# Stationary operands of fp32r matmuls moved to six different places modulo 512 bytes

## The chip, the cores and the metric

The kernel runs on one core of one Trainium2 chip. The metric is the device time of one execution in microseconds, from several runs on the same chip; the profile is of one further execution. Engines are named as in the profile: PE is TensorE's matmuls, PEld its weight loads, DVE is VectorE, ACT is ScalarE, POOL is GpSimd and SP is SyncE, which issues most DMAs.

## The reference, cut to what matters

The input x has the shape (4, 1024, 1024). Its last axis is eight groups of 128, and each group has its own small feed-forward network; then comes a layer norm with a scale and a shift computed from a condition vector, a silu, and a full 1024 by 1024 projection that is added to x.

```python
xr = x.reshape(B, T, 8, 128)
h = gelu(einsum('btel,elf->btef', xr, W1) + b1)          # 128 -> 512, per group
y = einsum('btef,efl->btel', h, W2) + b2                 # 512 -> 128, per group
eo = silu(emb) @ emb_W + emb_b
scale, shift = split(eo[:, None, :], 2, axis=-1)
hn = layernorm(y.reshape(B, T, 1024), ln_g, ln_b) * (1 + scale) + shift
out = x + silu(hn) @ out_W + out_b
```

## The kernel before

**Three products for one.** Every large product is made in fp32r, the fast form of fp32 on TensorE. Each operand is split into a high part (a rounding cast) and a low part (operand minus high part), and a product is the sum of three matmuls: high with high, low with high, high with low. A matmul holds one operand still (the stationary one, 128 x 128 words, 512 bytes in each partition) and streams the other past it (the moving one, 512 columns, 2,048 bytes in each partition). Each matmul is preceded on TensorE by its own load of the stationary operand (LDWEIGHTS); 3,096 matmuls are of this form.

**First phase, lines 782 and 798.** The work is cut into 32 items (a group g and a block t of 1,024 tokens), each of four chunks of 128 hidden features. For chunk m, `first(m)` (L782) does six matmuls: stationary are 128 columns of W1's high or low part, moving are the halves of xT_hi or xT_lo. `second(m)` (L798) does six matmuls: stationary are 128 columns of W2's parts, moving are the halves of g_hi or g_lo, gelu's result. `first` runs two chunks ahead of `second`. The very first chunk has its own matmuls (L842). The weights of a group lie in one of four slots, slot g % 4, each of four rows of 512 words: W1 high, W1 low, W2 high, W2 low. An item has 48 matmuls and each slot serves 8 items, so 384 matmuls draw on each slot. DVE fills a slot in `split_raw` (L529 casts, L531 subtracts), one item or more ahead.

**Embedding, line 809.** During item 9, `embed` multiplies the condition vector by emb_W in plain fp32: stationary are 32 columns of cond_silu for chunk k = 0 to 7, moving are 512 columns of emb_raw. Chunk k of cond_silu begins at 128 k bytes from a multiple of 512.

**Second phase, lines 820 and 876.** The normalised activations are made for 16 pairs of 128-token blocks. ACT and DVE bring pair p through the norm and silu, ACT rounds it into s_hi[p % 2] (L424), DVE subtracts into s_lo[p % 2] (L660). `project(q, g)` (L820) then does six matmuls for block q and group g: here the silu parts are stationary (128 words of them) and the halves of oW_hi or oW_lo, the split out_W, are moving. The last block is done in pieces of 512, 256 and 256 columns (L876, 72 matmuls). So 768 matmuls draw on the buffers of parity 0 and about as many on those of parity 1. DVE adds each finished block to x (`finish`, L729; the last one L756), and SP stores it.

**Order and queues.** The order on each engine is written out by hand, with semaphores between engines. SP issues the loads and stores in order; POOL does two reductions over partitions for each pair and adds the bias rows.

**Where things lie.** All tiles are placed by hand with `at(name, shape, offset)`. The base is 33 x 512 bytes; the region R0, in which the weight slots, xT, gelu's parts, silu's parts and the residual rows lie, begins at 182 x 512. Before the change the stationary operands W, s_hi and s_lo, and the moving operands xT and g parts, begin at multiples of 1,024 bytes; oW_hi and oW_lo, moving, begin at odd multiples of 512. As every cut in them is a multiple of 512 bytes, every stationary and every moving operand of the 3,096 matmuls begins at place 0 modulo 512.

Of the kernel before, what the change touches and what calls it, by code (L numbers as in the profile page):

```python
# [5 lines left out]
P = 128  # L6
F32 = mybir.dt.float32
F32R = mybir.dt.float32r
# [7 lines left out]
def cond_ffn_program(nc, x, xT, vectors, W1, W2, emb_W, out_W, out_b, out):  # L16
    B, T, D = x.shape
    G, L, FF = W1.shape
# [3 lines left out]
    TA = 2 * BANK  # L22
    NT = B * T // TA
    TP = 2 * P
# [5 lines left out]
    HG = G // 2  # L30
# [12 lines left out]
    WS = 4  # L43

    LOADS = [("W", 0), ("W", 1), ("O", 0), ("W", 2), ("O", 1), ("O", 2), ("W", 3), ("O", 3), ("W", 4), ("O", 4),
             ("W", 5), ("O", 5), ("W", 6), ("O", 6), ("W", 7), ("O", 7)]
    SPLIT_ITEM = [None, 1, 2, 3, 5, 6, 7, 8, 9, 10, 11, 12, 13, 14, 16, 19]
# [29 lines left out]
    with ExitStack() as ctx:  # L79
        KB = 1024  # L80
        BASE = 33 * 512

        def at(name, shape, offset, dt=F32):
            return nc.alloc_sbuf_tensor_at(name, shape, dt, offset=BASE + offset)

        def sem(name):
            return ctx.enter_context(nc.semaphore(name))
# [23 lines left out]
        R0 = S0 + 10752  # L111


        emb_raw = [at(f"emb_raw{k}", [P, 2 * D], R0 + o * KB) for k, o in enumerate((0, 104, 112, 120))]
        emb_raw += [at(f"emb_raw{4 + k}", [P, 2 * D], (16 + 8 * k + 16 * (k // 2)) * KB) for k in range(4)]
        wraw = at("wraw", [P, 2, 2 * FF], R0 + 8 * KB)
        W = at("W", [P, WS, 4, FF], R0 + 16 * KB, F32R)
        xT_raw = at("xT_raw", [P, 2, TA], R0 + 48 * KB)
        xT_hi = at("xT_hi", [P, 2, TA], R0 + 56 * KB, F32R)
        xT_lo = at("xT_lo", [P, 2, TA], R0 + 64 * KB, F32R)  # L120
        g_raw = at("g_raw", [P, 2, TA], R0 + 72 * KB)
        g_hi = at("g_hi", [P, 2, TA], R0 + 80 * KB, F32R)
        g_lo = at("g_lo", [P, 2, TA], R0 + 88 * KB, F32R)
        y_stage = at("y_stage", [P, 2, TA], R0 + 96 * KB)

        yb0 = at("yb0", [P, G, TP], R0)
        tanh0 = at("tanh0", [P, G, TP], R0 + 8 * KB)
        s_lo0 = at("s_lo0", [P, G, TP], R0 + 8 * KB, F32R)
        s_hi1 = at("s_hi1", [P, G, TP], R0 + 16 * KB, F32R)
        s_lo1 = at("s_lo1", [P, G, TP], R0 + 24 * KB, F32R)  # L130
        res = at("res", [P, 4, D], R0 + 48 * KB)
        yb2 = at("yb2", [P, G, TP], R0 + 64 * KB)
        yb1 = at("yb1", [P, G, TP], R0 + 104 * KB)
        sq = at("sq", [P, G, TP], R0 + 112 * KB)
        out_b_all = at("out_b_all", [P, D], R0 + 120 * KB)
        s_hi0 = at("s_hi0", [P, G, TP], R0 + 124 * KB, F32R)
        mean_part1 = at("mean_part1", [P, HG, TP], R0 + 124 * KB)
        yb = (yb0, yb1, yb2)
        s_hi = (s_hi0, s_hi1)
        s_lo = (s_lo0, s_lo1)  # L140
        W1_HI, W1_LO, W2_HI, W2_LO = range(4)
# [14 lines left out]
        w0_rounded = sem("w0_rounded")  # L156
        w0_split = sem("w0_split")
        w_rounded = sem("w_rounded")
# [53 lines left out]
        def ring(m):  # L212
            return pair(2 * (m % 2))

        def y_psum(n):
            return pair(4 + 2 * (n % 2))
# [24 lines left out]
        def _(sp):  # L241
# [4 lines left out]
            def load_raw(j):  # L246
                kind, g = LOADS[j]
                s = j % 2
                if kind == "W":
                    sp.dma_start(wraw[:, s, 0:FF], W1[g]).then_inc(wraw_landed[s], 16)  # L250
# [126 lines left out]
        def _(act):  # L377
# [67 lines left out]
                act.wait_ge(x0_landed[h], 16)  # L445
                nc.scalar.copy(xT_hi[:, 0, part], xT_raw[:, 0, part]).then_inc(xhi_done if h else x0_hi, 1)
            act.wait_ge(w1_landed, 16)
            nc.scalar.copy(W[:, 0, W1_HI, P:FF], wraw[:, 0, P:FF]).then_inc(w_rounded, 1)
            act.wait_ge(vec_landed, 16)
            gelu(0)  # L450
            gelu(1)
            for m in range(M):
                n, c = divmod(m, C)
# [55 lines left out]
        def _(dve):  # L509
# [3 lines left out]
            def split_raw(j, h):  # L513
                kind, g = LOADS[j]
                half = slice(h * FF, (h + 1) * FF)
                if kind == "W":
                    hi, lo = W[:, g % WS, 2 * h], W[:, g % WS, 2 * h + 1]
                    if g >= WS:
                        dve.wait_ge(s2_done, C * (LAST_ITEM[g - WS] + 1))
                else:  # L520
                    hi, lo = oW_hi[:, g, half], oW_lo[:, g, half]
                    if g >= OUT_BEHIND:
                        dve.wait_ge(emb_chunk, 1)
                if j == 0:
                    dve.wait_ge(w2_landed, 16)
                else:
                    dve.wait_ge(wraw_landed[j % 2], 32 * sum(q % 2 == j % 2 for q in range(1, j + 1)))
                raw = wraw[:, j % 2, half]
                nc.vector.tensor_copy(hi, raw).then_inc(w_rounded, 1)  # L529
                dve.wait_ge(w_rounded, 2 * j + h + 1)  # L530
                nc.vector.tensor_tensor(lo, raw, hi.bitcast(F32), ALU.subtract).then_inc(w_split, 1)  # L531


            dve.wait_ge(w0_landed, 16)
            nc.vector.tensor_copy(W[:, 0, W1_HI, 0:P], wraw[:, 0, 0:P]).then_inc(w0_rounded, 1)
            dve.wait_ge(w0_rounded, 1)
            nc.vector.tensor_tensor(W[:, 0, W1_LO, 0:P], wraw[:, 0, 0:P], W[:, 0, W1_HI, 0:P].bitcast(F32),
                                    ALU.subtract).then_inc(w0_split, 1)

            def rest_x0(h):  # L540
# [5 lines left out]
            rest_x0(0)  # L546
            rest_x0(1)
            dve.wait_ge(w_rounded, 1)
            nc.vector.tensor_tensor(W[:, 0, W1_LO, P:FF], wraw[:, 0, P:FF], W[:, 0, W1_HI, P:FF].bitcast(F32),
                                    ALU.subtract).then_inc(w_split, 1)  # L550
            split_raw(0, 1)

# [113 lines left out]
            for m in range(M):  # L666
                n, c = divmod(m, C)
# [92 lines left out]
        def _(pe):  # L760
            def first(m, low_part=None):
                n, c = divmod(m, C)
                g = ORDER[n][0]
                cut = slice(c * P, (c + 1) * P)
                if m == 2:
                    pe.wait_ge(gelu0_half, 1)
                if m >= 3:
                    pe.wait_ge(gelu_done, m - 1)
                parts = [(W1_HI, xT_hi), (W1_LO, xT_hi), (W1_HI, xT_lo)]
                if m == 1:  # L770

                    parts = [parts[0], parts[2], parts[1]]
                for k, (w, v) in enumerate(parts):
                    if m == 1 and k == 2:
                        pe.wait_ge(w_split, 1)
                    if k == 2 and low_part is not None:
                        pe.wait_ge(xlo_done, low_part)
                    for h in range(2):
                        half = slice(h * BANK, (h + 1) * BANK)
                        if (m, k, h) == (2, 0, 1):  # L780
                            pe.wait_ge(gelu_done, 1)
                        mm = nc.tensor.matmul(ring(m)[:, half], W[:, g % WS, w, cut], v[:, n % 2, half],  # L782
                                              start=(k == 0), stop=(k == 2))
                mm.then_inc(s1_done, 1)

            def second(m):
                n, c = divmod(m, C)
                g = ORDER[n][0]
                cut = slice(c * P, (c + 1) * P)
                if c == 0 and n >= 2:  # L790
                    pe.wait_ge(y_staged, n - 1)
                pe.wait_ge(ghi_act if act_rounds(m) else ghi_dve, ROUNDED[m])
                for k, (w, v) in enumerate(((W2_HI, g_hi), (W2_LO, g_hi), (W2_HI, g_lo))):
                    if k == 2:
                        pe.wait_ge(glo_done, m + 1)
                    for h in range(2):
                        half = slice(h * BANK, (h + 1) * BANK)
                        mm = nc.tensor.matmul(y_psum(n)[:, half], W[:, g % WS, w, cut], v[:, m % 2, half],  # L798
                                              start=(c == 0 and k == 0), stop=(c == C - 1 and k == 2))
                mm.then_inc(s2_done, 1)  # L800

# [29 lines left out]
            for k, h in ((0, 0), (1, 0), (0, 1), (1, 1), (2, 0), (2, 1)):  # L831
                w, v = ((W1_HI, xT_hi), (W1_LO, xT_hi), (W1_HI, xT_lo))[k]
                half = slice(h * BANK, (h + 1) * BANK)
                if (k, h) == (0, 0):
                    pe.wait_ge(w0_rounded, 1)
                if k == 0:
                    pe.wait_ge(xhi_done if h else x0_hi, 1)
                if (k, h) == (1, 0):
                    pe.wait_ge(w0_split, 1)
                if k == 2:  # L840
                    pe.wait_ge(xlo_done if h else x0_lo, 1)
                mm = nc.tensor.matmul(ring(0)[:, half], W[:, 0, w, 0:P], v[:, 0, half],  # L842
                                      start=(k == 0), stop=(k == 2))
            mm.then_inc(s1_done, 1)
            pe.wait_ge(w_rounded, 1)
# [1 line left out]
            for m in range(M):  # L847
                n, c = divmod(m, C)
# [3 lines left out]
                if m + 2 < M:  # L852
                    if c == 2:
                        pe.wait_ge(xhi_done, n + 2)
                        g = ORDER[n + 1][0]
# [70 lines left out]
```

## Time and profile before

| | |
|---|---|
| median of 3 runs | 714.5 us (714.12 to 714.75) |
| the profiled execution | 714.68 us, of which its span (first to last instruction) is 712.6 us |
| PE busy | 708.9 us, 99% of the span, 3,164 matmuls |
| PEld busy | 581.6 us, 82% |
| DVE, ACT, POOL busy | 524.0 us (74%), 451.3 us (63%), 95.9 us (13%) |
| granted TensorE clock | 1.000 |

A matmul's own duration in the profile (389 ns for 512 columns) is longer than the time from its start to the next one's start, because matmuls overlap in the array. What TensorE spends on one is the distance between starts, called its pitch below. The chain of waits is followed back from the last instruction to whatever released each step; a line in it such as "PE psum L820 x1482" is a run of 1,482 matmuls with no other engine between them.

### The profile page before, as it was taken

Reading aid. Unit: us, or ns where it says so; the run is one execution under the profiler, and the core shown is the slowest. Engines: PE = TensorE matmul, PEld = TensorE weight load, DVE = VectorE, ACT = ScalarE, POOL = GpSimd, SP = SyncE. Lnnn points to the kernel's source line nnn. Section 1 sums busy time; section 2 is a strip of 40 time slices with the busy share of each in tenths; the row PEclk is TensorE's granted clock in tenths of the full one; section 3 lists DMA queues with packets and bytes.
Section 4 is the critical chain, followed back from the end, with each engine's and each line's share of the span. In section 5 each row is a group of like instructions: output and inputs, shape, how many; then the busy total and the mean of one; then the engine's idle time right before and its main releaser. Section 6 shows DMA issues by size and latency. Waiting matters only on the chain.

```text
span 712.6 us, 8196 instructions
## 1 busy us (share of the span) xinstructions
PE 708.9 (99%) x3164; PEld 581.6 (82%) x3164; DVE 524.0 (74%) x555; ACT 451.3 (63%) x494; POOL 95.9 (13%) x68
## 2 busy tenths in 40 slices
PE   9999999999999999999999999999999999999998
PEld 6888885888888888888888888888888888888887
DVE  6887885888777779889976878767678676687511
ACT  6787784787787788898872665554455454555500
POOL 0000000000000010200102332331322322222100
PEclk9999999999999999999999999999999999999999
DMA  5567572554413713223169766667566676565531
GB/s 180 179 236 264 188 255 89 179 113 156 149 59 118 257 69 119 94 84 119 48 230 277 222 198 187 182 192 227 175 199 170 189 222 197 187 177 136 160 118 60
DMA packets 55607, 118.62 MB, mean 166 GB/s; under 512 B 11904, under 2 KB 32896, under 8 KB 52496
## 3 DMA queue, kind: packets, MB, share of 16 engines
q1 hardware_dynamic: 42608, 101.22, 40.7%
q0 software_dynamic: 4608, 16.78, 12.0%
q10 hardware_dynamic: 8352, 0.10, 0.7%
q8 instruction: 25, 0.41, 0.2%
q14 instruction: 14, 0.11, 0.1%
HBM read 67.72 MB, written 33.59 MB: 142 GB/s over the span
## 4 chain that ended last, share of the span: by engine, by line
PE 99%; DVE 0%; issue 0%
PE psum L820 47%; PE psum L798 24%; PE psum L782 24%; PE psum L876 2%; PE psum L809 1%; PE psum L828 1%; PE psum L842 0%; DVE res L756 0%
## 5 line engine op out<-in xcount | busy, mean ns | idle before, releaser
L569 DVE TENSOR_TENSOR g_lo<-g_raw,g_hi 128x1024 fp32r<-128x1024 f32 x128 | 158.5, 1239 | 61.0 <-ACT g_hi L405 58.8
L399 ACT ACTIVATE g_raw<-psum,cols 128x1024 f32<-128x1024 f32 x127 | 141.8, 1117 | 57.9 <-PE psum L782 51.2
L820 PE MATMUL psum<-oW_lo,s_hi 128*128 128x512 f32 x496 | 152.8, 389 | 0.0
L820 PE MATMUL psum<-oW_hi,s_lo 128*128 128x512 f32 x496 | 152.6, 389 | 0.0
L820 PE MATMUL psum<-oW_hi,s_hi 128*128 128x512 f32 x496 | 152.6, 389 | 0.0
L798 PE MATMUL psum<-g_hi,W 128*128 128x512 f32 x512 | 136.8, 389 | 0.0
L782 PE MATMUL psum<-xT_hi,W 128*128 128x512 f32 x508 | 136.0, 390 | 0.0
L798 PEld LDWEIGHTS psum<-g_hi,W 128*128 128x128 f32 x512 | 96.1, 188 | 19.9
L782 PEld LDWEIGHTS psum<-xT_hi,W 128*128 128x128 f32 x508 | 95.2, 188 | 20.7 <-issue 0.8
L729 DVE TENSOR_TENSOR res<-psum,res 128x1024 f32<-128x1024 f32 x31 | 38.0, 1224 | 98.7 <-PE psum L820 92.1
L820 PEld LDWEIGHTS psum<-oW_hi,s_lo 128*128 128x128 f32 x496 | 93.1, 188 | 19.3
L820 PEld LDWEIGHTS psum<-oW_lo,s_hi 128*128 128x128 f32 x496 | 93.1, 188 | 19.3
L820 PEld LDWEIGHTS psum<-oW_hi,s_hi 128*128 128x128 f32 x496 | 93.1, 188 | 19.2
L498 ACT ACTIVATE yb<-yb,mod_c,mod_a 128x256 f32<-128x256 f32 x120 | 62.3, 591 | 56.2 <-DVE yb L642 56.2
L344 POOL PARTITION_ALL_REDUCE mean_all<-mean_total x16 | 40.6, 2538 | 366.0 <-DVE mean_total L615 366.0
L798 PE MATMUL psum<-g_lo,W 128*128 128x512 f32 x256 | 78.9, 389 | 0.0
L782 PE MATMUL psum<-xT_lo,W 128*128 128x512 f32 x254 | 78.2, 389 | 0.0
L405 ACT CAST g_hi<-g_raw 128x1024 fp32r<-128x1024 f32 x63 | 66.2, 1051 | 9.3 <-PE psum L798 8.1
L419 ACT ACTIVATE sq<-yb 128x1024 f32<-128x1024 f32 x32 | 34.0, 1062 | 46.5 <-DVE yb L620 45.5
L798 PEld LDWEIGHTS psum<-g_lo,W 128*128 128x128 f32 x256 | 48.0, 188 | 10.1
L782 PEld LDWEIGHTS psum<-xT_lo,W 128*128 128x128 f32 x254 | 47.7, 188 | 9.9
L351 POOL PARTITION_ALL_REDUCE var_all<-var_total x16 | 28.6, 1788 | 147.8 <-DVE var_total L633 147.8
(73 smaller groups left out, 588.3 us busy)
## 6 DMA issues: line engine op xcount, KB each, us to landing
y_scratch<-y_stage SPq DMA_DIRECT2D x32, 512.0 KB, 3.0
yb<-y_scratch SPq DMA_DIRECT2D x16, 1024.0 KB, 4.9
res<-in_x SPq DMA_DIRECT2D x32, 512.0 KB, 6.0
res<-out_b_all POOLq DMA_DIRECT2D x32, 512.0 KB, 4.5
xT_raw<-in_xT SPq DMA_DIRECT2D x31, 512.0 KB, 4.4
out<-res SPq DMA_DIRECT2D x31, 512.0 KB, 3.9
emb_raw<-in_emb_W SPq DMA_DIRECT2D x8, 1024.0 KB, 7.1
wraw<-in_out_W SPq DMA_DIRECT2D x16, 256.0 KB, 4.8
```

The costliest lines, as they stand in the source:

```text
L344: nc.gpsimd.partition_all_reduce(mean_all[:], mean_total[:], P, bass.bass_isa.ReduceOp.add).then_inc(mean_done, 1)
L351: nc.gpsimd.partition_all_reduce(var_all[:], var_total[:], P, bass.bass_isa.ReduceOp.add).then_inc(var_done, 1)
L399: nc.scalar.activation(g_raw[:, m % 2], ring(m), ACT.Gelu, bias=cols[:, R_B1 + k:R_B1 + k + 1]).then_inc(gelu_done, 1)
L405: nc.scalar.copy(g_hi[:, m % 2], g_raw[:, m % 2]).then_inc(ghi_act, 1)
L419: nc.scalar.activation(sq[:, half_of(h)], yb[p % 3][:, half_of(h)], ACT.Square).then_inc(squared, 1)
L498: nc.scalar.activation(yb[p % 3][:, g], yb[p % 3][:, g], ACT.Silu, scale=mod_a[:, b, g:g + 1], bias=mod_c[:, b, g:g + 1]).then_inc(silu_do ...
L569: nc.vector.tensor_tensor(g_lo[:, m % 2], g_raw[:, m % 2], g_hi[:, m % 2].bitcast(F32), ALU.subtract).then_inc(glo_done, 1)
L729: nc.vector.tensor_tensor(res[:, q % 4], proj(q), res[:, q % 4], ALU.add).then_inc(out_ready, 1)
L782: mm = nc.tensor.matmul(ring(m)[:, half], W[:, g % WS, w, cut], v[:, n % 2, half], start=(k == 0), stop=(k == 2))
L798: mm = nc.tensor.matmul(y_psum(n)[:, half], W[:, g % WS, w, cut], v[:, m % 2, half], start=(c == 0 and k == 0), stop=(c == C - 1 and k == 2))
L820: mm = nc.tensor.matmul(proj(q)[:, half], v[:, g, cut], w[:, g, half], start=(g == 0 and k == 0), stop=(g == G - 1 and k == 2))
L876: mm = nc.tensor.matmul(last_proj(j), v[:, g, cut], w[:, g, cols_k], start=(g == 0 and k == 0), stop=(g == G - 1 and k == 2))
```

## The change

Only addresses change; each instruction stays as it is, with its semaphores and its order. The weight tensor W becomes four tensors, one for each slot, which begin at 64, 128, 256 and 448 bytes past a multiple of 512. Silu's parts of parity 0 (s_hi0, s_lo0) begin at 320 past one, those of parity 1 (s_hi1, s_lo1) at 192 past one (+704 and +832 in the diff are 512 + 192 and 512 + 320). A row cut of 128 words out of them begins at the same place, so each slot and each parity has one place for all its matmuls. What lies above the slots in R0 moves up by 512 bytes to make room, and so stays at multiples of 512; oW_hi, oW_lo, cond_silu and the tiles at the bottom of R0 stay where they were.

```diff
-        emb_raw = [at(f"emb_raw{k}", [P, 2 * D], R0 + o * KB) for k, o in enumerate((0, 104, 112, 120))]
+        emb_raw = [at(f"emb_raw{k}", [P, 2 * D], R0 + o * KB + (512 if o else 0)) for k, o in enumerate((0, 104, 112, 120))]
...
-        W = at("W", [P, WS, 4, FF], R0 + 16 * KB, F32R)
-        xT_raw = at("xT_raw", [P, 2, TA], R0 + 48 * KB)
-        xT_hi = at("xT_hi", [P, 2, TA], R0 + 56 * KB, F32R)
...
-        g_lo = at("g_lo", [P, 2, TA], R0 + 88 * KB, F32R)
-        y_stage = at("y_stage", [P, 2, TA], R0 + 96 * KB)
+        W = [at(f"W{s}", [P, 4, FF], R0 + (16 + 8 * s) * KB + o, F32R) for s, o in enumerate((64, 128, 256, 448))]
+        xT_raw = at("xT_raw", [P, 2, TA], R0 + 48 * KB + 512)
+        xT_hi = at("xT_hi", [P, 2, TA], R0 + 56 * KB + 512, F32R)
...
+        g_lo = at("g_lo", [P, 2, TA], R0 + 88 * KB + 512, F32R)
+        y_stage = at("y_stage", [P, 2, TA], R0 + 96 * KB + 512)
...
-        s_lo0 = at("s_lo0", [P, G, TP], R0 + 8 * KB, F32R)
-        s_hi1 = at("s_hi1", [P, G, TP], R0 + 16 * KB, F32R)
-        s_lo1 = at("s_lo1", [P, G, TP], R0 + 24 * KB, F32R)
-        res = at("res", [P, 4, D], R0 + 48 * KB)
-        yb2 = at("yb2", [P, G, TP], R0 + 64 * KB)
-        yb1 = at("yb1", [P, G, TP], R0 + 104 * KB)
...
-        s_hi0 = at("s_hi0", [P, G, TP], R0 + 124 * KB, F32R)
+        s_lo0 = at("s_lo0", [P, G, TP], R0 + 8 * KB + 320, F32R)
+        s_hi1 = at("s_hi1", [P, G, TP], R0 + 16 * KB + 704, F32R)
+        s_lo1 = at("s_lo1", [P, G, TP], R0 + 24 * KB + 704, F32R)
+        res = at("res", [P, 4, D], R0 + 48 * KB + 512)
+        yb2 = at("yb2", [P, G, TP], R0 + 64 * KB + 512)
+        yb1 = at("yb1", [P, G, TP], R0 + 104 * KB + 512)
...
+        s_hi0 = at("s_hi0", [P, G, TP], R0 + 124 * KB + 832, F32R)
...
-                        mm = nc.tensor.matmul(ring(m)[:, half], W[:, g % WS, w, cut], v[:, n % 2, half],
+                        mm = nc.tensor.matmul(ring(m)[:, half], W[g % WS][:, w, cut], v[:, n % 2, half],
```

The other lines of the diff rewrite `W[:, g % WS, ...]` as `W[g % WS][:, ...]` in the same way.

## Rows read from the trace of the kernel before

**Rows 1.** The page, parts 1, 2 and 4: busy time, slices, chain that ended last.

```profile
PE 708.9 (99%) x3164; PEld 581.6 (82%) x3164; DVE 524.0 (74%) x555; ACT 451.3 (63%) x494; POOL 95.9 (13%) x68
...
PEclk9999999999999999999999999999999999999999
...
PE psum L820 47%; PE psum L798 24%; PE psum L782 24%; PE psum L876 2%; PE psum L809 1%; PE psum L828 1%; PE psum L842 0%; DVE res L756 0%
```

**Rows 2.** The chain in order of time: start us, length us, what.

```profile
0.76 3.75 PE psum L828 x4
...
68.41 1.36 PE psum L782 x6
69.77 1.36 PE psum L798 x6
...
362.62 335.92 PE psum L820 x1482
698.54 11.20 PE psum L876 x72
```

**Rows 3.** Timeline of PE, the last block: start us, length us, what.

```profile
698.38 0.39 PE L876 MATMUL psum<-oW_hi,s_hi 128*128 128x512 f32 x1
...
703.82 0.28 PE L876 MATMUL psum<-oW_hi,s_hi 128*128 128x256 f32 x1
...
709.45 0.28 PE L876 MATMUL psum<-oW_hi,s_lo 128*128 128x256 f32 x1
```

**Rows 4.** Stretches: length, PE, PEld, DVE, ACT, POOL busy (count), clock, DMA share, GB/s.

```profile
20.00:60.00 40.00, 40.00 (x178) 33.15 (x177) 33.70 (x41) 30.79 (x31) 0.00 (x0) 1.00 0.67 232
...
320.00:355.00 35.00, 35.00 (x157) 28.97 (x156) 33.65 (x39) 30.17 (x30) 1.79 (x1) 1.00 0.22 76
400.00:450.00 50.00, 50.00 (x223) 41.40 (x222) 37.16 (x37) 27.57 (x35) 14.98 (x10) 1.00 0.71 211
...
650.00:695.00 45.00, 45.00 (x201) 37.26 (x200) 19.87 (x19) 15.88 (x22) 7.77 (x6) 1.00 0.46 129
```

**Rows 5.** Timeline of PEld in the embedding, chunks 1 to 7.

```profile
112.31 0.13 PEld L809 LDWEIGHTS psum<-emb_raw,cond_silu 128*32 128x32 f32 x4 [0.30 <-issue]
...
117.89 0.13 PEld L809 LDWEIGHTS psum<-emb_raw,cond_silu 128*32 128x32 f32 x4 [0.30 <-issue]
```

**Rows 6.** Timeline of PE around 303 us, and two rows of PEld there.

```profile
302.59 1.07 PE L798 MATMUL psum<-g_hi,W 128*128 128x512 f32 x4
303.50 0.63 PE L798 MATMUL psum<-g_lo,W 128*128 128x512 f32 x2
303.97 1.08 PE L782 MATMUL psum<-xT_hi,W 128*128 128x512 f32 x4
304.89 0.62 PE L782 MATMUL psum<-xT_lo,W 128*128 128x512 f32 x2
305.34 0.39 PE L798 MATMUL psum<-g_hi,W 128*128 128x512 f32 x1
...
303.30 0.40 PEld L798 LDWEIGHTS psum<-g_lo,W 128*128 128x128 f32 x2
...
305.12 0.41 PEld L798 LDWEIGHTS psum<-g_hi,W 128*128 128x128 f32 x2
```

**Rows 7.** Groups by line: count, then busy us, mean ns of one, idle before.

```profile
L529 DVE CAST oW_hi<-wraw 128x512 fp32r<-128x512 f32 x16 | 6.7, 420 | 0.0
L529 DVE CAST W<-wraw 128x512 fp32r<-128x512 f32 x15 | 6.3, 421 | 0.5 <-DMA wraw<-in_W 0.5
L531 DVE TENSOR_TENSOR W<-wraw,W 128x512 fp32r<-128x512 f32 x15 | 10.4, 692 | 0.5
```

**Rows 8.** Timeline of DVE, one pair of the second phase.

```profile
521.14 1.22 DVE L660 TENSOR_TENSOR s_lo<-yb,s_hi 128x1024 fp32r<-128x1024 f32 x1
524.50 1.23 DVE L729 TENSOR_TENSOR res<-psum,res 128x1024 f32<-128x1024 f32 x1 [2.15 <-PE psum L820]
...
527.91 1.22 DVE L660 TENSOR_TENSOR s_lo<-yb,s_hi 128x1024 fp32r<-128x1024 f32 x1
```

More of the change, by code:

```diff
@@ L119, in cond_ffn_program @@
-        xT_hi = at("xT_hi", [P, 2, TA], R0 + 56 * KB, F32R)
-        xT_lo = at("xT_lo", [P, 2, TA], R0 + 64 * KB, F32R)
-        g_raw = at("g_raw", [P, 2, TA], R0 + 72 * KB)
-        g_hi = at("g_hi", [P, 2, TA], R0 + 80 * KB, F32R)
-        g_lo = at("g_lo", [P, 2, TA], R0 + 88 * KB, F32R)
-        y_stage = at("y_stage", [P, 2, TA], R0 + 96 * KB)
+        W = [at(f"W{s}", [P, 4, FF], R0 + (16 + 8 * s) * KB + o, F32R) for s, o in enumerate((64, 128, 256, 448))]
+        xT_raw = at("xT_raw", [P, 2, TA], R0 + 48 * KB + 512)
@@ L126, in cond_ffn_program @@
+        xT_hi = at("xT_hi", [P, 2, TA], R0 + 56 * KB + 512, F32R)
+        xT_lo = at("xT_lo", [P, 2, TA], R0 + 64 * KB + 512, F32R)
+        g_raw = at("g_raw", [P, 2, TA], R0 + 72 * KB + 512)
+        g_hi = at("g_hi", [P, 2, TA], R0 + 80 * KB + 512, F32R)
+        g_lo = at("g_lo", [P, 2, TA], R0 + 88 * KB + 512, F32R)
+        y_stage = at("y_stage", [P, 2, TA], R0 + 96 * KB + 512)
         yb0 = at("yb0", [P, G, TP], R0)
         tanh0 = at("tanh0", [P, G, TP], R0 + 8 * KB)
-        s_lo0 = at("s_lo0", [P, G, TP], R0 + 8 * KB, F32R)
@@ L129, in cond_ffn_program @@
-        s_hi1 = at("s_hi1", [P, G, TP], R0 + 16 * KB, F32R)
-        s_lo1 = at("s_lo1", [P, G, TP], R0 + 24 * KB, F32R)
-        res = at("res", [P, 4, D], R0 + 48 * KB)
-        yb2 = at("yb2", [P, G, TP], R0 + 64 * KB)
-        yb1 = at("yb1", [P, G, TP], R0 + 104 * KB)
-        sq = at("sq", [P, G, TP], R0 + 112 * KB)
-        out_b_all = at("out_b_all", [P, D], R0 + 120 * KB)
-        s_hi0 = at("s_hi0", [P, G, TP], R0 + 124 * KB, F32R)
-        mean_part1 = at("mean_part1", [P, HG, TP], R0 + 124 * KB)
+        s_lo0 = at("s_lo0", [P, G, TP], R0 + 8 * KB + 320, F32R)
@@ new lines, in cond_ffn_program @@
+        s_hi1 = at("s_hi1", [P, G, TP], R0 + 16 * KB + 704, F32R)
[3 more added lines that the diff above has]
+        yb1 = at("yb1", [P, G, TP], R0 + 104 * KB + 512)
+        sq = at("sq", [P, G, TP], R0 + 112 * KB + 512)
+        out_b_all = at("out_b_all", [P, D], R0 + 120 * KB + 512)
+        s_hi0 = at("s_hi0", [P, G, TP], R0 + 124 * KB + 832, F32R)
+        mean_part1 = at("mean_part1", [P, HG, TP], R0 + 124 * KB + 512)
@@ L447, in _ @@
             act.wait_ge(w1_landed, 16)
-            nc.scalar.copy(W[:, 0, W1_HI, P:FF], wraw[:, 0, P:FF]).then_inc(w_rounded, 1)
+            nc.scalar.copy(W[0][:, W1_HI, P:FF], wraw[:, 0, P:FF]).then_inc(w_rounded, 1)
             act.wait_ge(vec_landed, 16)
@@ L516, in split_raw @@
                 if kind == "W":
-                    hi, lo = W[:, g % WS, 2 * h], W[:, g % WS, 2 * h + 1]
+                    hi, lo = W[g % WS][:, 2 * h], W[g % WS][:, 2 * h + 1]
                     if g >= WS:
@@ L534, in _ @@
             dve.wait_ge(w0_landed, 16)
-            nc.vector.tensor_copy(W[:, 0, W1_HI, 0:P], wraw[:, 0, 0:P]).then_inc(w0_rounded, 1)
+            nc.vector.tensor_copy(W[0][:, W1_HI, 0:P], wraw[:, 0, 0:P]).then_inc(w0_rounded, 1)
             dve.wait_ge(w0_rounded, 1)
-            nc.vector.tensor_tensor(W[:, 0, W1_LO, 0:P], wraw[:, 0, 0:P], W[:, 0, W1_HI, 0:P].bitcast(F32),
+            nc.vector.tensor_tensor(W[0][:, W1_LO, 0:P], wraw[:, 0, 0:P], W[0][:, W1_HI, 0:P].bitcast(F32),
                                     ALU.subtract).then_inc(w0_split, 1)
@@ L548, in _ @@
             dve.wait_ge(w_rounded, 1)
-            nc.vector.tensor_tensor(W[:, 0, W1_LO, P:FF], wraw[:, 0, P:FF], W[:, 0, W1_HI, P:FF].bitcast(F32),
+            nc.vector.tensor_tensor(W[0][:, W1_LO, P:FF], wraw[:, 0, P:FF], W[0][:, W1_HI, P:FF].bitcast(F32),
                                     ALU.subtract).then_inc(w_split, 1)
@@ L797, in second @@
                         half = slice(h * BANK, (h + 1) * BANK)
-                        mm = nc.tensor.matmul(y_psum(n)[:, half], W[:, g % WS, w, cut], v[:, m % 2, half],
+                        mm = nc.tensor.matmul(y_psum(n)[:, half], W[g % WS][:, w, cut], v[:, m % 2, half],
                                               start=(c == 0 and k == 0), stop=(c == C - 1 and k == 2))
@@ L841, in _ @@
                     pe.wait_ge(xlo_done if h else x0_lo, 1)
-                mm = nc.tensor.matmul(ring(0)[:, half], W[:, 0, w, 0:P], v[:, 0, half],
+                mm = nc.tensor.matmul(ring(0)[:, half], W[0][:, w, 0:P], v[:, 0, half],
                                       start=(k == 0), stop=(k == 2))
```

## The prediction

> **What bounds the kernel now.** I read the page first: PE is busy for 99% of the span at a granted clock of 1.000 throughout, and the chain that ended last is PE from end to end, with 47% of the span in L820, 24% each in L798 and L782 and hardly anything in another engine [rows 1]. So the time is the number of matmuls times their pitch, and I then looked for the pitch. In the chain in order of time, 1,482 matmuls of the projection take 335.92 us without a break, which is 226.67 ns each; in the first phase six matmuls take 1.36 us, the same 226.67 ns [rows 2]. The last block tells what this pitch is made of: its 24 matmuls of 512 columns run from 698.38 to 703.82 us (226.7 ns each), and from the first to the last of its 48 of 256 columns there are 47 steps in 5.63 us (119.8 ns each) [rows 3]. 256 columns more cost 106.9 ns, so a column costs 0.417 ns (2.4 GHz, in line with the granted clock), 512 columns cost 213.3 ns, and 13.3 ns of every matmul are a fixed part that does not grow with the columns. It is as long as 32 columns. Each matmul comes with one weight load, so the fixed part is what the load can cost beyond the stream.
>
> The sum of the profiled execution: 3,048 matmuls of 512 columns at 226.67 ns are 690.9 us, 48 of 256 at 119.8 ns are 5.8 us, the embedding's 64 about 7.0 us, the four at the opening up to 4.5 us [rows 2], and from the start of the last matmul (709.45) to the end of the span another 3.2 us [rows 3]. That is 711.4 of 712.6 us; the rest is waits near the start. The execution took 714.68 us, 2.1 us more than its span, and the median of the runs is 714.5 us.
>
> **The change, part by part.** No instruction, semaphore or DMA is added, taken away or moved past another, so only the duration of what is there can change.
>
> *Destinations of DVE and ACT.* DVE's casts and subtractions write W at 64 to 448 bytes past a multiple of 512, ACT and DVE write silu's parts at 192 or 320 past one. The nearest rows are casts into oW_hi, at an odd multiple of 512, and into W, at a multiple of 1,024: 420 and 421 ns [rows 7], so that step costs nothing; a place inside 512 no row shows for them. From below the cost is zero. From above, a cast that fell to the subtraction's 692 ns would lose 0.27 us, and 31 of both kinds of slot and row filling 8.4 us of DVE time in all [rows 7], in a phase where DVE has 6.3 us idle in 40 [rows 4] and a slot is filled an item (48 matmuls, 10.9 us) ahead. Silu's parts have cover too: the second half of s_lo is done at 529.13 us, while the block that DVE finished at 524.50 is followed by another block of 48 matmuls, 10.9 us, before the next pair begins at about 535 [rows 8], 6 us later. If that cover were gone, PE would wait for slo_done with the next pair's projection behind it. I take zero.
>
> *Moves by 512 bytes* of xT, gelu's parts, res, yb1, yb2 and emb_raw. Before the change the moving operands of the first phase lie at multiples of 1,024 and oW at odd multiples of 512, and both phases have the pitch of 226.67 ns [rows 2]. So which multiple of 512 a moving operand begins at is worth nothing, and I take zero.
>
> *The place of the stationary operand inside 512 bytes.* This is the only part with a lever: 3,096 loads, each with a fixed part of 13.3 ns. No load of 128 fp32r columns in this trace begins off a multiple of 512, so its cost has to be bounded. From below: the whole fixed part goes, 3,096 times 13.3 ns or 41.3 us. From above: it doubles, 41.3 us more. Three things in the trace place it between.
>
> First, the pitch holds through very different surroundings: 222 or 223 matmuls in 50 us, 157 in 35, 201 in 45, whether DVE is busy for 96% of the stretch (33.65 of 35) or 44% (19.87 of 45), ACT for 86% or 35%, and the DMA share is 0.71 or 0.22 [rows 4]. Three engines and the DMAs read and write the same partitions at all sorts of addresses during these stretches, and PE never loses a nanosecond. A stream that collided with others by address would show it as scatter. That speaks for a fixed step at each change of weights, which no address moves.
>
> Second, the embedding is a small case of what the change does. Its stationary chunks begin at 128 k bytes modulo 512, against moving operands at multiples of 512, and 13 even steps from 112.31 to 117.89 us take 0.429 us each [rows 5]. Places 0, 128, 256 and 384 cost the same there. It is weak evidence, since these loads have 32 columns and the matmuls are plain fp32 with half the pace.
>
> Third, and against it: the pitch is not always 226.67 ns. Usually a load starts with the matmul ahead of it: the load at 305.12 us stands one pitch after 304.89. At 303.30 us a load came some 30 ns late (three pitches after 302.59 is 303.27), and the six matmuls from 303.50 to 304.89 us took 1.39 us, 231.7 ns each, before the old pitch came back [rows 6]. So the fixed part depends on when a load runs against the stream, 5 ns more when it is off its usual time. If time matters, place might, since a stream that passes 9.6 bytes per nanosecond covers 192 bytes in 20 ns. All that was seen off the usual time was dearer, none cheaper.
>
> I take zero: of the two ends, the rows with places inside 512 (the embedding's) lie on neither. One column more in each load would be 3,096 times 0.417 ns, 1.3 us; less than what a measurement of this kernel can tell from no change, 0.2% or 1.43 us, which is 0.46 ns per matmul.
>
> [...]
>
> The sum: 714.5 plus 0 plus 0 plus 0, so 714.5 us.
>
> **The rivals.** *Faster: the load and the stream collide because both begin at place 0.* A load reads 512 bytes, one whole round of places, and the fixed part is 32 columns, 128 bytes of the stream: it looks as if the stream waited until the load was a quarter of a round ahead. Then a place 128 or more away from 0, either way, would be free of it: slots 1 and 2 (2 x 384 matmuls) and both parities (1,560), and places 64 and 448 would save half. That is 2,328 times 13.3 ns and 768 times 6.7 ns, 31.0 and 5.1 us, which gives 678 us. For it speaks the size of 128 bytes and the lateness of [rows 6]; against it speak the embedding's even steps and that no late load was ever cheaper. It decides from 0.46 ns saved per matmul on average. [...]
>
> *Slower: a load that straddles a multiple of 512 costs more.* At place 0 each load lies within one stretch of 512 bytes, and at all six new places in two, and its timing against the stream leaves the one at which the pitch is 226.67 ns. The nearest price is the disturbed stretch: 5 ns a matmul [rows 6], 3,096 times that is 15.5 us, so 730 us; if only some of the places are hit, less. The end is 756 us, the fixed part doubled. For it speaks that 226.67 ns is the lowest pitch in the trace and has been seen only at place 0; against it the embedding, whose loads at 128 and so on cost nothing but lie within one stretch of 512. It decides from the same 0.46 ns.
>
> *The writes become the bound*: the 8.4 us of slower casts above would have to meet a PE that waits for them, about 716 to 723 us. PE waits for nothing of the kind now, so this has 2 in 100.
>
> **How the numbers follow.** No measurable change has 0.63: even pitch in all surroundings, and the embedding. Slower has 0.20, 0.18 by the loads and 0.02 by the writes, and faster has 0.17; a little more for slower because the one departure in the trace was dearer. The likeliest case gives 714.5 us, and its own range is 713.3 to 715.8 us. For 8 in 10 I add the slower case as far as its first price, 731 us (some 0.13 of its 0.20), and of the faster case what hits only some places and by part, down to 705 us (0.04). The full faster case, near 678 us, lies outside.
>
> **What would show it.** Right: the projection's run of 1,482 matmuls still takes about 336 us, pairs of even and odd parity the same 21.8 us each, and each item 10.9 us whichever slot it uses. Faster or slower by place: items of slots 0 to 3 differ in the chain (six matmuls off 1.36 us), or the blocks of the two parities do. Writes as the bound: gaps on PE released by DVE's W or s_lo. The prediction is wrong if a place that serves a quarter of the matmuls or more (a parity does) shows a pitch 2 ns or more off 226.67.

## The result and the profile after

The changed kernel takes 728.14 us (727.85 to 728.44, 4 runs) against 714.62 us (714.12 to 714.79, 4 runs) for the kernel before: 1.019 times as long, 95% interval 1.0173 to 1.0208. It is slower by 13.5 us. The prediction was 714.5 us with no measurable change as the likeliest case; the measured time lies in its range (705 to 731 us) but in the slower case, which had 0.20.

The page of the kernel after, its busy times and its chain; to be read against [rows 1]. All lines of the code stand one lower than before.

```profile
span 725.8 us, 8196 instructions
...
PE 722.2 (99%) x3164; PEld 581.2 (80%) x3164; DVE 524.4 (72%) x555; ACT 452.7 (62%) x494; POOL 96.0 (13%) x68
...
PE psum L821 48%; PE psum L799 24%; PE psum L783 24%; PE psum L877 2%; PE psum L810 1%; PE psum L829 1%; PE psum L843 0%; DVE res L757 0%
```

PE is busy 13.3 us longer with the same 3,164 matmuls, the other engines are as busy as they were, and the chain is still PE from end to end. So nothing waits; the matmuls themselves take longer from start to start. The chain in order of time says where:

```profile
4.52 1.82 PE psum L843 x6
...
12.00 1.40 PE psum L799 x6
...
40.00 1.40 PE psum L799 x6
...
60.95 1.40 PE psum L783 x6
...
94.41 1.38 PE psum L783 x6
...
113.51 7.00 PE psum L810 x64
...
367.67 344.33 PE psum L821 x1482
712.00 10.95 PE psum L877 x72
```

Against [rows 2] the projection begins 5.05 us later, its 1,482 matmuls take 8.41 us more (232.3 ns each, 226.67 before) and the last block 0.25 us less: together 13.2 us, the difference of the spans. In the first phase, 120 matmuls of slot 0 from 12.00 to 40.00 us take 233.3 ns each, and 144 of slot 1 from 60.95 to 94.41 us take 232.4 ns. The embedding's 64 matmuls take the 7.00 us that they took. (The first row, the opening six matmuls, is taken up further down.)

Timeline of PE after the change, for slot 2, slot 3, the second and the fourth pair of the projection (both of parity 1) and the pieces of 256 columns at the end:

```profile
123.30 1.07 PE L783 MATMUL psum<-xT_hi,W 128*128 128x512 f32 x4
...
128.74 1.07 PE L783 MATMUL psum<-xT_hi,W 128*128 128x512 f32 x4
...
150.55 1.08 PE L783 MATMUL psum<-xT_hi,W 128*128 128x512 f32 x4
...
175.27 1.08 PE L783 MATMUL psum<-xT_hi,W 128*128 128x512 f32 x4
...
399.71 0.63 PE L821 MATMUL psum<-oW_hi,s_hi 128*128 128x512 f32 x2
...
406.71 0.63 PE L821 MATMUL psum<-oW_hi,s_hi 128*128 128x512 f32 x2
...
434.69 0.62 PE L821 MATMUL psum<-oW_hi,s_hi 128*128 128x512 f32 x2
...
438.81 0.62 PE L821 MATMUL psum<-oW_hi,s_hi 128*128 128x512 f32 x2
...
717.34 0.28 PE L877 MATMUL psum<-oW_hi,s_hi 128*128 128x256 f32 x1
...
722.66 0.28 PE L877 MATMUL psum<-oW_hi,s_lo 128*128 128x256 f32 x1
```

Twelve matmuls lie between one L783 xT_hi row and the next. Slot 2, at 256: 24 matmuls in 5.44 us, 226.7 ns, no change. Slot 3, at 448: 108 in 24.72 us, 228.9 ns. The second pair: 30 in 7.00 us, 233.3 ns; the fourth pair, same buffers and same place: 18 in 4.12 us, 228.9 ns. And at the end, 47 steps in 5.32 us, 113.2 ns each where [rows 3] had 119.8: at 192 a matmul of 256 columns is cheaper than at 0. So in this kernel the price differs by place and by the length of the stream, and at one place it can take two values.

The writers kept their durations, against [rows 7] (DVE's groups after the change):

```profile
L532 DVE TENSOR_TENSOR W<-wraw,W 128x512 fp32r<-128x512 f32 x15 | 10.4, 692 | 0.5
...
L530 DVE CAST W<-wraw 128x512 fp32r<-128x512 f32 x15 | 6.3, 421 | 0.0
```

### The profile page after: what moved, and what is told of

Same layout as the page of the kernel before. It is cut to its first block, busy times and chain, and to the rows that moved or that the text cites. A ratio compares the mean times of both kernels' runs of the same rounds, so it can differ in the third digit from the quotient of the medians.

```text
span 725.8 us, 8196 instructions
## 1 busy us (share of the span) xinstructions
PE 722.2 (99%) x3164; PEld 581.2 (80%) x3164; DVE 524.4 (72%) x555; ACT 452.7 (62%) x494; POOL 96.0 (13%) x68
## 4 chain that ended last, share of the span: by engine, by line
PE 100%; DVE 0%; issue 0%
PE psum L821 48%; PE psum L799 24%; PE psum L783 24%; PE psum L877 2%; PE psum L810 1%; PE psum L829 1%; PE psum L843 0%; DVE res L757 0%
## 5 line engine op out<-in xcount | busy, mean ns | idle before, releaser
L821 PE MATMUL psum<-oW_hi,s_lo 128*128 128x512 f32 x496 | 155.6, 395 | 0.0
L821 PE MATMUL psum<-oW_lo,s_hi 128*128 128x512 f32 x496 | 155.5, 395 | 0.0
L821 PE MATMUL psum<-oW_hi,s_hi 128*128 128x512 f32 x496 | 155.4, 394 | 0.0
L799 PE MATMUL psum<-g_hi,W 128*128 128x512 f32 x512 | 138.8, 393 | 0.0
L783 PE MATMUL psum<-xT_hi,W 128*128 128x512 f32 x508 | 137.9, 393 | 0.0
L783 PEld LDWEIGHTS psum<-xT_hi,W 128*128 128x128 f32 x508 | 95.3, 188 | 22.5 <-issue 0.8
L783 PE MATMUL psum<-xT_lo,W 128*128 128x512 f32 x254 | 79.1, 393 | 0.0
L783 PEld LDWEIGHTS psum<-xT_lo,W 128*128 128x128 f32 x254 | 47.7, 188 | 10.8
```

The costliest lines, as they stand in the source:

```text
L783: mm = nc.tensor.matmul(ring(m)[:, half], W[g % WS][:, w, cut], v[:, n % 2, half], start=(k == 0), stop=(k == 2))
L799: mm = nc.tensor.matmul(y_psum(n)[:, half], W[g % WS][:, w, cut], v[:, m % 2, half], start=(c == 0 and k == 0), stop=(c == C - 1 and k == 2))
L821: mm = nc.tensor.matmul(proj(q)[:, half], v[:, g, cut], w[:, g, half], start=(g == 0 and k == 0), stop=(g == G - 1 and k == 2))
```

## The experiments

All vary only places, but for two that also cut the last block differently; none leaves work out. "Place" is the distance of a stationary operand's start from a multiple of 512, "stream" the moving operand; diffs are against the changed kernel and show the lines that matter. Times are of one execution, beside the kernel before on the same chip (once, or the median of 13 where its time is 714.31 us), but for the kernel with all at 256, which ran ten times; the steps from start to start, on which the verdicts rest, are of hundreds of matmuls in a profile.

**Load or meeting?** The first two kernels ask whether it is the load that lies badly (theory A) or the load and the stream that stand badly to each other (theory B). Both move all streams by 64 bytes (oW_lo, gelu's parts and the rest above the slots as in the lines shown). The first has W at 0 and silu's parts at 256, the second has all of them at 64.

```diff
-        oW_hi = at("oW_hi", [P, G, D], 0, F32R)
+        oW_hi = at("oW_hi", [P, G, D], 64, F32R)
...
-        xT_hi = at("xT_hi", [P, 2, TA], R0 + 56 * KB + 512, F32R)
+        xT_hi = at("xT_hi", [P, 2, TA], R0 + 56 * KB + 576, F32R)
```

> Stationary operands back at multiples of 256 (W at 0, silu's parts at 256, a place that cost nothing as slot 2), all moving operands at 64 past a multiple of 512. Theory A (what costs is where the load itself lies: off a multiple of 256 it touches one stretch of 256 bytes more) expects the pitch of before, 226.67 ns everywhere, and about 714.6 us. Theory B (what counts is the place of the load against that of the stream, modulo 256) expects what a load at 192 against a stream at 0 showed, 229 to 233 ns, and 722 to 735 us.

> Stationary and moving operands both at 64 past a multiple of 512. Theory A expects the pitch that slot 0 had at 64, 233.5 ns, for all 3,096 matmuls: 6.8 ns more each, about 735 us. Theory B expects 226.67 ns, as the two stand to each other as before: about 714.6 us.

The first took 721.29 us, the second 713.77 us, beside 713.75 us for the kernel before. The projection in the two chains, streams alone and both moved:

```profile
365.90 339.21 PE psum L821 x1482
```

```profile
361.99 335.92 PE psum L821 x1482
```

With the streams displaced and the loads where they had been, a matmul takes 228.9 ns (the low end of B's figures, so the time is 0.7 us under its range); with both displaced by 64 it is back at 226.67. Theory A, which expected the reverse, falls. So for matmuls of 512 columns what counts is the distance of load and stream. In the first kernel a load stands at 192 to its stream, as parity 1 does in the change, but its pieces of 256 columns take other steps than the 113.2 ns there: 47 in 5.54 us, 117.9 ns.

```profile
710.44 0.28 PE L877 MATMUL psum<-oW_hi,s_hi 128*128 128x256 f32 x1
...
715.98 0.28 PE L877 MATMUL psum<-oW_hi,s_lo 128*128 128x256 f32 x1
```

For streams that short the distance alone does not tell the step.

**What period?** The change with every stationary operand at 256, silu's other three parts like the one shown:

```diff
-        W = [at(f"W{s}", [P, 4, FF], R0 + (16 + 8 * s) * KB + o, F32R) for s, o in enumerate((64, 128, 256, 448))]
+        W = [at(f"W{s}", [P, 4, FF], R0 + (16 + 8 * s) * KB + o, F32R) for s, o in enumerate((256, 256, 256, 256))]
...
-        s_lo0 = at("s_lo0", [P, G, TP], R0 + 8 * KB + 320, F32R)
+        s_lo0 = at("s_lo0", [P, G, TP], R0 + 8 * KB + 256, F32R)
```

> The change with every stationary operand at 256 instead of its own place: four weight tensors, all tiles above them 512 bytes higher, no place off a multiple of 256. If only the places off a multiple of 256 cost, it takes the time of the kernel before within 0.2%. If crossing a multiple of 512 costs, or moving the streams by 512 bytes, it is slower.

It took 714.42 us against 714.31, ratio 1.0001 (0.9992 to 1.0011, 10 and 13 runs), with the projection's row at 335.92 us:

```profile
362.53 335.92 PE psum L821 x1482
```

So places 256 bytes apart are alike (a half or a quarter of that is not the period, since 128 and 64 cost 5.9 and 6.6 ns in the change), crossing a multiple of 512 costs nothing, and nor do the four tensors or the 512 bytes by which the streams moved.

**Which places?** Four kernels set each slot and each parity to a place of its own, as the change does. The first one's edit; the other three put the slots at 16, 48, 176, 240, at 8, 80, 112, 144 and at 184, 200, 244, 252, and the parities at 160 and 32, at 208 and 4 and at 248 and 236.

```diff
-        W = [at(f"W{s}", [P, 4, FF], R0 + (16 + 8 * s) * KB + o, F32R) for s, o in enumerate((64, 128, 256, 448))]
+        W = [at(f"W{s}", [P, 4, FF], R0 + (16 + 8 * s) * KB + o, F32R) for s, o in enumerate((32, 96, 160, 224))]
...
-        s_lo0 = at("s_lo0", [P, G, TP], R0 + 8 * KB + 320, F32R)
-        s_hi1 = at("s_hi1", [P, G, TP], R0 + 16 * KB + 704, F32R)
+        s_lo0 = at("s_lo0", [P, G, TP], R0 + 8 * KB + 224, F32R)
+        s_hi1 = at("s_hi1", [P, G, TP], R0 + 16 * KB + 608, F32R)
```

> Moving operands at 0; slots 0 to 3 at 32, 96, 160, 224, parity 0 at 224, parity 1 at 96. Theory A expects one price for every place off a multiple of 256, 229 to 234 ns, and so 725 to 735 us. Theory B expects a price that changes with the place; places next to 0 (32 and 224) nearer to 226.67 ns than those in the middle (96, 160). Neither forecasts a pitch under 226.67 ns, and one would be a way to a faster kernel.

> Moving operands at 0; slots 0 to 3 at 16, 48, 176, 240, parity 0 at 160, parity 1 at 32. Theory A expects 229 to 234 ns at each place and 725 to 735 us. Theory B expects 16 and 240 close to 226.67 ns, 48 and 176 close to 233 ns, and each parity the pitch that the slot at the same place has in the run beside it.

> Moving operands at 0; slots 0 to 3 at 8, 80, 112, 144, parity 0 at 208, parity 1 at 4: the places that the two scans left out, and two below 16 bytes. Theory B expects 230 to 234 ns at 80 to 208. If the stream and the load meet in lines of 16 bytes or more, 4 and 8 leave most words in the line they were in but let each load touch one more: between 226.67 and 233 ns. A pitch under 226.67 ns anywhere would be a way to a faster kernel.

> Moving operands at 0; slots 0 to 3 at 184, 200, 244, 252, parity 0 at 248, parity 1 at 236: the side below a multiple of 256, where 240 took 228.4 ns, the least of all displaced places. If the price falls on towards 256 from below, 244 to 252 lie between 226.67 and 228.4 ns, and any pitch under 226.67 ns would be a way to a faster kernel. If 0 is a place by itself, as 4 and 8 above it suggest (232.4 and 230.7 ns), they lie at 228 to 233 ns. Time 719 to 733 us.

They took 735.29, 730.74, 731.88 and 731.41 us. The projection of the first, 233.7 ns a matmul:

```profile
372.53 346.39 PE psum L821 x1482
```

The table is the mean step in ns from one start to the next over the matmuls of 512 columns of one slot (some 320 to 360 steps) or one parity (712 or 759), from the starts in the profiles of these four, of the change and of the kernel before; the opening and steps over 260 ns are left out, and two figures are two buffers at the same place.

```
place mod 256   0: 226.7-226.9    4: 232.4    8: 230.7   16: 233.3   32: 232.9, 233.3
               48: 233.3         64: 233.3   80: 232.1   96: 234.2  112: 233.3  128: 232.6
              144: 233.3        160: 233.3-4 176: 229.9 184: 231.9  192: 229.4, 231.3
              200: 230.8        208: 232.0  224: 233.3-4 236: 231.7 240: 228.4
              244: 233.2        248: 233.3  252: 232.6
```

Places with the same remainder by 256 agree at 64 and 320 (both 233.3), while 192 gave two means: slot 3 stays near the 228.9 ns of its 108 matmuls above, and parity 1 had two values by turns. The price is no smooth curve: 4 bytes on either side of 0 cost 5.7 and 5.9 ns, and 240 is cheaper than 252. That places nearer to 0 are cheaper, as theory B was put, falls with 16, 32 and 224 (233 ns); 0 is a place by itself. None of the 24 places is under 226.67 ns, so none of these kernels beats the kernel before. That is so for 512 columns. For the pieces of 256 at the end the order is another: 118.6, 118.2, 118.2 and 119.9 ns in these four kernels (parity 1 at 96, 32, 4 and 236), against 119.8 at place 0.

**Are the prices added load by load?** The weights alone, as in the change, with all four of silu's parts at 256:

```diff
-        s_lo0 = at("s_lo0", [P, G, TP], R0 + 8 * KB + 320, F32R)
-        s_hi1 = at("s_hi1", [P, G, TP], R0 + 16 * KB + 704, F32R)
+        s_lo0 = at("s_lo0", [P, G, TP], R0 + 8 * KB + 256, F32R)
+        s_hi1 = at("s_hi1", [P, G, TP], R0 + 16 * KB + 256, F32R)
```

> Slots at 64, 128, 256, 448 as in the change, silu's parts at 256 instead of 320 and 192. If the price is paid load by load, the first phase pays what its slots showed after the change (233.5, 232.6, 226.7 and 229.9 ns), 384 matmuls each: 2.6, 2.3, 0 and 1.2 us, so 6.1 us over the kernel before, and the projection goes back to 226.67 ns. If the writes of DVE and ACT at odd places had any part in it, the sum would come out otherwise.

720.14 us, 5.8 us over the kernel before (6.1 expected), each slot with the step it has in the table, and the projection back at 335.92 us:

```profile
368.19 335.92 PE psum L821 x1482
```

The 5.8 us and what the projection and the last block lost in the change (8.41 less 0.25 us) make 14.0 us, where the change took 13.5; so the two parts add up to within 0.5 us.

Then the stream of one product of the three displaced, everything else at multiples of 256 but the two emb_raw that share its place:

```diff
-        oW_lo = at("oW_lo", [P, G, D], 32 * KB, F32R)
+        oW_lo = at("oW_lo", [P, G, D], 32 * KB + 192, F32R)
```

> Every load at a multiple of 256 and every stream too, but for oW_lo, which lies at 192: in the projection two streams of six in a group are displaced, in the order hi, hi, lo, lo, hi, hi. A load against a displaced stream stands at 64 to it, which showed 233.4 ns. Theory B1 (a load collides with the stream that runs while it is fetched, that of the matmul before) expects the two matmuls on oW_lo to take 233 ns each to the next start, 467 ns for the pair, and the hi pairs 453 ns. Theory B2 (a load must fit its own matmul's stream) expects the last hi and the first lo matmul to be long: 460, 460 and 453 ns. Both: 2 of 6 of 1,560 matmuls by 6.7 ns, 3.5 us over the kernel before. Theory A expects no change.

720.84 us, 6.5 us over the kernel before, nearly twice what either form of B expected. The projection:

```profile
362.21 342.50 PE psum L821 x1482
```

That is 231.1 ns for every matmul on average: the pairs that meet nothing displaced are slow as well, and B1 and B2 could not be told apart. To separate them, only the last group of oW_lo was moved, two streams in 48 matmuls (the lines that choose between the two tensors are left out):

```diff
-        oW_lo = at("oW_lo", [P, G, D], 32 * KB, F32R)
+        oW_lo = at("oW_lo", [P, G - 1, D], 32 * KB, F32R)
+        oW_lo7 = at("oW_lo7", [P, 1, D], 60 * KB + 192, F32R)
```

> Every load and stream at a multiple of 256, except oW_lo's rows of the last group, g = 7, at 192: two displaced streams in every 48 matmuls, so each is an isolated push on a steady pitch. Theory B1 (a load collides with the stream running while it is fetched) expects the hi pair ahead of the displaced pair at 453 ns and the first long step to begin with the displaced stream itself. Theory B2 (a load must fit its own stream) expects the hi pair at 460 ns. If each matmul is priced by itself, the two cost 2 x 6.7 ns x 32 blocks, 0.4 us; if the push carries on through the matmuls after it, as the five at 304 us in the kernel before, the cost is two to four times that and the pitch comes back to 226.67 ns within the next group.

It took 715.64 us, 1.7 us over the 713.95 us of the kernel before, of which 1.02 us are the projection's. Timeline of PE around one displaced pair (the third row):

```profile
417.81 0.62 PE L826 MATMUL psum<-oW_hi,s_lo 128*128 128x512 f32 x2
...
425.06 0.62 PE L826 MATMUL psum<-oW_hi,s_hi 128*128 128x512 f32 x2
425.52 0.63 PE L826 MATMUL psum<-oW_lo,s_hi 128*128 128x512 f32 x2
...
427.36 0.62 PE L826 MATMUL psum<-oW_hi,s_lo 128*128 128x512 f32 x2
...
431.44 0.62 PE L826 MATMUL psum<-oW_hi,s_lo 128*128 128x512 f32 x2
```

The 32 matmuls up to 425.06 us take 226.6 ns each, the eight from 425.52 to 427.36 take 230, the 18 after them 226.7. Single steps from start to start in ns, out of the profile's starts, in one block (the others show the same within 1 ns):

```
group 6   hi 227 227   lo 226 227   s_lo 227 226
group 7   hi 227 227   lo 233 233   s_lo 226 236     <- lo displaced
next      hi 228 233   lo 231 226   s_lo 227 227
```

The first long step (233 ns) begins with the first displaced stream itself, and the one before it (227) is untouched. That stream starts at 425.52 us, and a load starts under it, 3 ns later, which is that of the matmul after it. So B1 holds: a load meets the stream that runs while it is fetched. The push then goes on for five more steps, though load and stream stand as always, and dies out. Its last four steps, 236, 228, 233 and 231, are also how the disturbed stretch of [rows 6] ends (236, 228, 232, 231 out of its starts). In the kernel with all of oW_lo displaced, every group steps by about 228 and 232 (hi), 231 and 233 (lo), 226 and 236 (s_lo): the next push comes before the last one has died out, which makes the 231.1 ns. The projection took 336.94 us, 1.02 us over 335.92, which is 33 ns in each of 31 blocks where two matmuls by themselves would be 13.

**Where do two prices at one place come from, and what is the fixed part?** The last block was cut in pieces of 512, 384 and 128 columns, once with all at place 0 (or 256), once with parity 1 at 192.

```diff
-    LAST = [slice(0, BANK), slice(BANK, BANK + BANK // 2), slice(BANK + BANK // 2, D)]
+    LAST = [slice(0, BANK), slice(BANK, BANK + 3 * P), slice(BANK + 3 * P, D)]
```

> Place 0 (or 256) everywhere; the last block in pieces of 512, 384 and 128 columns instead of 512, 256 and 256. My reading F (a column is 0.417 ns and place 0 has a fixed part of 13.3 ns) expects 173.3 ns for a matmul of 384 columns and 66.7 for one of 128. Reading P (every column costs 0.4427 ns, one in sixteen lost, which is 226.67 for 512 and the 113.3 ns that 256 columns took against a load at 192, and the place adds to that in steps of 6.7 ns) expects 170.0 or 176.7 ns, and 56.7 or 63.3.

> As the run beside it, but parity 1 of silu's parts, to which the last block belongs, at 192. Reading F has no number for the place; what 256 columns showed at 192 (6.7 ns beyond 106.7) gives 166.7 ns for 384 columns and 60.0 for 128. Reading P expects 170.0 and 56.7 at best. In the change parity 1 had two pitches by turns, 233.3 and 229 ns, and the pairs ahead of it differed; if what came before chooses between them, all pairs of parity 1, which now all follow a steady 226.67 ns, should show one and the same: 229 or 233.3 ns, about 1.8 or 5.0 us over the kernel before.

714.95 and 716.63 us, 1.0 and 2.7 us over the kernel before. Timeline of PE, all at 0: the tenth matmul of 384 columns, the first two of 128 and the last:

```profile
705.26 0.33 PE L877 MATMUL psum<-oW_hi,s_hi 128*128 128x384 f32 x1
...
707.86 0.22 PE L877 MATMUL psum<-oW_hi,s_hi 128*128 128x128 f32 x1
707.92 0.27 PE L877 MATMUL psum<-oW_lo,s_hi 128*128 128x128 f32 x1
...
710.37 0.28 PE L877 MATMUL psum<-oW_hi,s_lo 128*128 128x128 f32 x1
```

and with parity 1 at 192:

```profile
705.21 0.34 PE L877 MATMUL psum<-oW_hi,s_hi 128*128 128x384 f32 x1
...
709.37 0.22 PE L877 MATMUL psum<-oW_hi,s_hi 128*128 128x128 f32 x1
```

At place 0 a matmul of 384 columns takes 173.3 ns once the step has settled (15 in 2.60 us), as reading F says: 0.417 ns a column and 13.3 ns besides, at 256, 384 and 512 columns alike. Reading P falls. At 192 it takes 173.3 ns too (24 in 4.16 us), where both readings had less; with 256 columns at 192 it was 113.2. So off place 0 the part beside the columns depends on their number. For 128 columns both readings were far off: 22 steps in 2.45 us, 111 ns, which neither the columns nor 13.3 ns explain. The first of them, behind the long streams, still took 60 ns (707.86 to 707.92), and from that of the third on the weight loads start an even 111.7 ns apart (21 steps in 2.345 us, in the second kernel too):

```profile
707.97 0.19 PEld L877 LDWEIGHTS psum<-oW_hi,s_lo 128*128 128x128 f32 x1
...
710.31 0.19 PEld L877 LDWEIGHTS psum<-oW_hi,s_lo 128*128 128x128 f32 x1
```

What sets that step is not shown. These short pieces are also why the first kernel is 1.0 us over the kernel before: its uneven pieces at the end cost that much more.

In the second kernel every pair of parity 1 now shows the same 228.9 ns, after pairs of parity 0 that all run at 226.67, and the projection takes 337.52 us, 1.6 us more (1.8 expected):

```profile
362.36 337.52 PE psum L821 x1482
```

In the change, parity 1 had 233.3 and 228.9 by turns. The pairs of parity 0 ahead of them have one mean, 233.3 ns, but not one sequence of steps: 233, 233 and 234 ns ahead of a pair at 233.3, 236 and 231 in turn ahead of one at 228.9. The buffers come round in the same order in the second kernel, where all pairs of parity 1 are alike. So what ran before chooses; how, these runs do not show.

## Why the prediction was wrong

*What bounds the kernel:* right. PE has 99% of the span before and after, and the time is the number of matmuls times their step. The split of 226.67 ns into 213.3 and a fixed 13.3 is right at place 0 for 256 to 512 columns (384 confirm it), but it holds neither for 128 columns (111 ns) nor for other places (113.2 ns for 256 columns at 192). The traces give the granted clock as a share, 1.000, and no frequency: the 2.4 GHz is only one column in 0.417 ns, written as a rate.

*Destinations and moves by 512 bytes, taken at zero:* right. The casts and subtractions into W kept 421 and 692 ns, and with all at 256 the time is that of before within 0.1%.

*The place of the stationary operand inside 512 bytes, taken at zero:* this is the step that failed. It is 4.4 ns a matmul on average, 13.5 us over 3,096, against bounds of 13.3 ns either way. By places: 384 matmuls in each slot at 6.6, 5.9, 0.2 and 2.7 ns are 5.9 us; parity 0's 768 at 6.6 ns and parity 1's 720 at 4.6 ns are 8.4 us, and the projection's 8.41 come from them. The chain shows 5.05 us ahead of the projection and not 5.9, mostly because the first six matmuls took 1.82 us in this execution and 2.50 before (three of their steps from start to start were 427 ns before and none over 375 after; they took between 1.8 and 2.4 us in most other kernels here). The chain before had:

```profile
4.54 2.50 PE psum L842 x6
```

Three arguments led to the zero. *Even pitch in all surroundings* was read as a step that no address moves. The evenness is real, but it says only that what DVE, ACT, POOL and the DMAs did in those stretches left PE's step alone. The two that meet are both PE's, and in the kernel before they stood alike in every matmul, so the trace could not show what another distance costs. *The embedding* was called weak evidence and then decided the choice ("the rows with places inside 512 (the embedding's) lie on neither"). In the kernel before the loads of its chunks 2, 3, 4 and 5, at 256, 384, 0 and 128, begin 0.86 us apart, two even steps of 0.43 us a chunk:

```profile
113.17 0.13 PEld L809 LDWEIGHTS psum<-emb_raw,cond_silu 128*32 128x32 f32 x4 [0.30 <-issue]
...
114.03 0.13 PEld L809 LDWEIGHTS psum<-emb_raw,cond_silu 128*32 128x32 f32 x4 [0.30 <-issue]
...
114.89 0.13 PEld L809 LDWEIGHTS psum<-emb_raw,cond_silu 128*32 128x32 f32 x4 [0.30 <-issue]
...
115.75 0.13 PEld L809 LDWEIGHTS psum<-emb_raw,cond_silu 128*32 128x32 f32 x4 [0.30 <-issue]
```

So these four places do cost the same there, and the 7.00 us did not move with the change. But its loads have 32 columns, and its plain fp32 matmuls of 512 columns start in groups of four, 0.429 us from group to group, where an fp32r matmul of 512 columns takes 0.227 us; and the fp32r loads at 64 and 128 paid 6.6 and 5.9 ns all the same. *The late load of [rows 6]*, which was set against these two, was the true sign: it showed that the step depends on how load and stream meet, with 5 ns a matmul as the price.

The runs give the place its price directly: an fp32r load 64 bytes off its stream of 512 columns costs 6.6 ns (233.3 ns a matmul, slot 0 of the change), and with load and stream both moved by 64 the step is 226.67 ns again.

*The rivals.* The slower one gave 730 us, 2 us over the measured time, at the price of the disturbed stretch. Its remark on timing was right; its mechanism, the load that straddles a multiple of 512, was not, since a load at 256 straddles one and costs nothing. That its time came so near is partly luck: it gave 5 ns to each of the six places, which cost from 0.2 to 6.6 ns. The faster one had the meeting of load and stream, with the sign turned: for 512 columns place 0 is not where they collide but the best of 24 places. The slower writes did not appear.

*The forecast signs.* That slots and parities differ in the chain, the sign of a price by place, is what the profile showed; a parity 2 ns or more off 226.67 was named as what would make the prediction wrong, and both parities were (by 6.6 and 4.6 ns).

Why 0 is the best place, what repeats every 256 bytes, and why a step settles at 226.67 or 233.33 ns or runs through 232, 226 and 229 in turn, these runs do not settle.

## What to carry to other kernels

Where TensorE is the bound, the pitch of its matmuls is the first thing to measure, start to start, and separately for each buffer that feeds it. With fp32r operands and streams of 512 columns, keep the stationary and the moving operands at the same place modulo 256 bytes: the three kernels that had all of them so (the one before, both moved by 64, all at 256) took 226.67 ns a matmul, and a matmul that is off takes up to 234.2 ns, 3% longer. A few displaced among many slow their neighbours too: two streams in 48 matmuls cost 33 ns where they alone would be 13. For shorter streams these runs give no such rule: 384 columns took 173.3 ns at 192 as at 0, and 256 took 113.2 to 119.9 ns off place 0 against 119.8 at it. An operation that never varies in a trace is no proof that it cannot: ask what stayed the same in all its instances.

## What was not expected of the hardware

A displaced pair of streams lengthens two steps of its own and four of the five after them, by 33 ns in all. At the same place, the same buffers ran at 233.3 or 228.9 ns a matmul depending on what had run before. A step of 256 columns can be shorter off place 0 (119.8 ns at 0; at a distance of 192 it was 113.2 with the load moved and 117.9 with the stream moved), while one of 384 takes 173.3 ns at 0 and at 192. And the matmuls of 128 columns start only every 111 ns, twice the 53 ns of their columns at 0.417 ns each.
